# Another order of the calls in the step loops of all engines

### Which function is being tuned?

```python
def attn_layer(x, Wqkv, qs, ksc, Wo):
    q, k, v = split_heads(x @ Wqkv)
    q, k = l2norm(q) * qs, l2norm(k) * ksc
    q = q * cos * scale + rotate_half(q) * sin * scale
    k = k * cos / scale + rotate_half(k) * sin / scale
    return local_attention(q, k, v) @ Wo          # softmax over at most 33 keys

def ffn_layer(x, g, bln, W1, b1, W2, b2):
    a, gate = split((layernorm(x) * g + bln) @ W1 + b1)
    return a * gelu(gate) @ W2 + b2

x = x + linear_attention(layernorm(x))
for stack in (ffn_stack, attention_b, ffn_stack):     # ffn_stack: six layers, below
    x = x + stack(layernorm(x))
# ffn_stack: x = attn_layer(shift_tokens(x)) + x; x = ffn_layer(shift_tokens(x)) + x
```

### Which lines change?

The operations are the same; their order in the loops of TensorE (first loop), ScalarE, VectorE and GpSimd (last) is another. The loops also begin at another point of the cycle: calls that stood at the end of a step with `step` now stand at the beginning of the next with `step - 1`, which alone alters no order, and one more step is run for them. Within the cycle these change their place: on TensorE the gates between the stacks; on ScalarE `exps(…, 1)`, `outputs(…, 0)`, `drain_qk(…, 0)`, `drain_qk(…, 3)` and, for the one layer without a feed-forward part, `take_qk`; on VectorE `transpose_weights(…, 1)`, `sum_squares(…, 2)` and `(…, 3)`, `turn(…, 2)`, `add_attention` and calls between the stacks. `qk_root` becomes ten calls, and some of its steps stand around other work. On GpSimd only the beginning of the cycle differs.

```diff
-STEPS = range(UNITS + 2)
+STEPS = range(UNITS + 3)
...
             for step in STEPS:
+                scores_mask(step - 1, 1)
+                scores(step - 1, 1)
+                ffn_out(step - 2)
+                between_stacks(step - 2, 0)
+                between_stacks(step - 2, 1)
+                between_stacks(step - 2, 2)
                 between_stacks(step - 2, 3)
                 between_stacks(step - 2, 4)
                 project_qk(step, 0)
                 project_qk(step, 1)
                 project_qk(step, 2)
                 values(step - 1, 0)
+                between_stacks(step - 2, 5)
                 project_qk(step, 3)
-                between_stacks(step - 2, 5)
                 values(step - 1, 1)
                 out_proj(step - 1, 0)
                 out_proj(step - 1, 1)
                 ffn_hidden(step - 1, 1)
                 transpose_qk(step, 3)
                 ffn_hidden(step - 1, 0)
-                scores_mask(step, 1)
-                scores(step, 1)
-                ffn_out(step - 1)
-                between_stacks(step - 1, 0)
-                between_stacks(step - 1, 1)
-                between_stacks(step - 1, 2)
...
             for step in STEPS:
+                place_before(step - 2, 1)
+                take_qk(step - 1, 1)
+                take_qk(step - 1, 2)
+                outputs(step - 2, 0)
+                take_qk(step - 1, 3)
+                take_squares(step - 1, 3)
+                outputs(step - 2, 1)
+                set_mid(step - 2)
+                drain_qk(step - 1, 0)
+                between_stacks(step - 3, 2)
+                mid_squares(step - 2)
+                drain_qk(step - 1, 1)
+                drain_qk(step - 1, 2)
+                take_v(step - 1, 0)
+                gelu(step - 2, 0)
+                drain_qk(step - 1, 3)
+                gelu(step - 2, 1)
+                gelu(step - 2, 2)
+                exps(step - 1, 0)
+                set_next(step - 2)
+                between_stacks(step - 2, 0)
+                exps(step - 1, 1)
                 take_v(step - 1, 1)
                 between_stacks(step - 2, 1)
-                exps(step - 1, 1)
                 take_squares(step, 0)
                 take_squares(step, 1)
                 place_before(step - 1, 0)
+                take_squares(step, 2)
                 take_qk(step, 0)
-                take_squares(step, 2)
-                take_qk(step, 1)
-                place_before(step - 1, 1)
-                take_qk(step, 2)
-                take_squares(step, 3)
-                outputs(step - 1, 0)
-                between_stacks(step - 2, 2)
-                outputs(step - 1, 1)
-                set_mid(step - 1)
-                mid_squares(step - 1)
-                take_qk(step, 3)
-                drain_qk(step, 0)
-                drain_qk(step, 1)
-                drain_qk(step, 2)
-                take_v(step, 0)
-                gelu(step - 1, 0)
-                gelu(step - 1, 1)
-                drain_qk(step, 3)
-                gelu(step - 1, 2)
-                exps(step, 0)
-                set_next(step - 1)
-                between_stacks(step - 1, 0)
...
                                   ALU.add).then_inc(summed, 1)
 
             @for_units(FFN_UNITS)
-            def qk_root(n, g):
+            def qk_root(n, g, i):
 
                 r = ffn_unit(n)
-                at, steps = QK_STEPS * r, rn_steps[g]
+                steps = rn_steps[g]
                 x, gg, t = rn_x[g], rn_g[g], rn_t[g]
                 y, u = rn[:, H * g:H * (g + 1)], rn_u[:, H * g:H * (g + 1)]
-                dve.wait_ge(summed, 4 * r + 2 * g + 2)
-
-                wait(dve, rot_done, 4 * (r - 1) + 2 * g + 2)
-                if g == 0:
-                    wait(dve, tp_drained, TP * n)
+                if i == 0:
+                    dve.wait_ge(summed, 4 * r + 2 * g + 2)
+                    if g == 0:
+                        wait(dve, tp_drained, TP * n)
+                    else:
+                        wait(dve, exped, 2 * n - 1)
+                    dve.tensor_scalar(x, ssq[:, H * g:H * (g + 1)], 1e-24, None, ALU.max).then_inc(steps, 1)
+                    return
+                dve.wait_ge(steps, QK_STEPS * r + i)
+                if i == 1:
+
+                    wait(dve, rot_done, 4 * (r - 1) + 2 * g + 2)
+                    guess(x, y).then_inc(steps, 1)
+                elif i in (2, 5):
+                    dve.tensor_tensor(gg, x, y, ALU.mult).then_inc(steps, 1)
...
                 else:
-                    wait(dve, exped, 2 * n - 1)
-                dve.tensor_scalar(x, ssq[:, H * g:H * (g + 1)], 1e-24, None, ALU.max).then_inc(steps, 1)
-                dve.wait_ge(steps, at + 1)
-                guess(x, y).then_inc(steps, 1)
-                dve.wait_ge(steps, at + 2)
-                dve.tensor_tensor(gg, x, y, ALU.mult).then_inc(steps, 1)
...
-                dve.wait_ge(steps, at + 9)
-                cubic_end(gg, y).then_inc(steps, 1)
+                    cubic_end(gg, y).then_inc(steps, 1)
 
...
             for step in STEPS:
+                scores_max(step - 1, 1)
+                scores_less_max(step - 1, 1)
+                between_stacks(step - 2, 0)
+                between_stacks(step - 2, 2)
+                weight_sums(step - 1, 0)
+                between_stacks(step - 2, 1)
+                between_stacks(step - 2, 3)
+                invert_sums(step - 1, 0)
+                between_stacks(step - 2, 4)
                 weight_sums(step - 1, 1)
                 invert_sums(step - 1, 1)
                 between_stacks(step - 2, 5)
                 transpose_weights(step - 1, 0)
                 turn(step, 0)
+                transpose_weights(step - 1, 1)
                 sum_squares(step, 0)
-                transpose_weights(step - 1, 1)
                 sum_squares(step, 1)
+                turn(step, 1)
+                qk_root(step, 0, 0)
+                qk_root(step, 0, 1)
+                qk_root(step, 0, 2)
+                sum_squares(step, 2)
+                qk_root(step, 0, 3)
+                qk_root(step, 0, 4)
+                qk_root(step, 0, 5)
+                qk_root(step, 0, 6)
+                qk_root(step, 0, 7)
+                qk_root(step, 0, 8)
+                qk_root(step, 0, 9)
+                sum_squares(step, 3)
+                qk_root(step, 1, 0)
+                turn(step, 2)
+                qk_root(step, 1, 1)
+                qk_root(step, 1, 2)
+                qk_root(step, 1, 3)
                 between_stacks(step - 2, 6)
-                turn(step, 1)
-                qk_root(step, 0)
-                sum_squares(step, 2)
-                sum_squares(step, 3)
-                turn(step, 2)
-                qk_root(step, 1)
+                qk_root(step, 1, 4)
+                qk_root(step, 1, 5)
+                qk_root(step, 1, 6)
+                qk_root(step, 1, 7)
+                qk_root(step, 1, 8)
+                qk_root(step, 1, 9)
+                add_attention(step - 1)
                 turn(step, 3)
                 mid_root(step - 1, 0)
                 mid_root(step - 1, 1)
                 mid_root(step - 1, 2)
+                between_stacks(step - 2, 7)
                 mid_root(step - 1, 3)
                 mid_root(step - 1, 4)
                 mid_root(step - 1, 5)
                 mid_keep(step - 1)
                 ffn_scale(step - 1)
-                between_stacks(step - 2, 7)
                 ffn_offset(step - 1)
                 scores_max(step, 0)
-                add_attention(step - 1)
                 scores_less_max(step, 0)
                 ffn_gated(step - 1, 0)
                 ffn_gated(step - 1, 1)
                 ffn_gated(step - 1, 2)
-                scores_max(step, 1)
-                scores_less_max(step, 1)
-                between_stacks(step - 1, 0)
-                between_stacks(step - 1, 2)
-                between_stacks(step - 1, 1)
-                weight_sums(step, 0)
-                between_stacks(step - 1, 3)
-                between_stacks(step - 1, 4)
-                invert_sums(step, 0)
...
             for step in STEPS:
+                place_own(step - 2, 1)
+                turn_add(step - 1, 0)
+                turn_add(step - 1, 1)
+                turn_norm(step - 1, 0)
+                turn_norm(step - 1, 1)
+                turn_add(step - 1, 2)
+                turn_norm(step - 1, 2)
+                turn_add(step - 1, 3)
+                turn_norm(step - 1, 3)
+                normalise(step - 1, 0)
+                normalise(step - 1, 1)
                 place_own(step - 1, 0)
-                place_own(step - 1, 1)
-                turn_add(step, 0)
-                turn_add(step, 1)
-                turn_norm(step, 0)
-                turn_norm(step, 1)
-                turn_add(step, 2)
-                turn_norm(step, 2)
-                turn_add(step, 3)
-                turn_norm(step, 3)
```

(32 more changed lines are left out.)

### Where does the old version spend its time?

One profiled execution on the slowest core, in us unless ns is written; L12 is line 12 of the kernel. 1 busy time (PEld: TensorE's weight loads), 2 busy tenths in 40 slices (PEclk: granted clock), 3 DMA queues, 4 the chain that ended last, 5 costly groups with the idle time before them and its releaser, 6 DMA issues.

```text
span 665.4 us, 14285 instructions; the slowest of 8 cores (657.9 to 665.4 us)
## 1 busy us (share of the span) xinstructions
PE 541.4 (81%) x5020; PEld 367.9 (55%) x5020; DVE 489.4 (74%) x1323; ACT 431.6 (65%) x852; POOL 368.4 (55%) x471
## 2 busy tenths in 40 slices
PE   4687898889878978986957878988988798789866
PEld 3434565556556755654735535755655565557555
DVE  2368788878888888795253788787788878888852
ACT  1035876776787768764645657668767876787672
POOL 7156458546755775582030855665576558556730
PEclk9978999898999999997969989889999998999887
DMA  8401022031111220220201111220220312100000
GB/s 260 172 1 62 4 70 92 1 97 64 32 68 64 65 97 1 65 64 1 97 1 64 47 53 63 65 97 1 89 73 1 97 65 65 35 0 2 1 5 4
DMA packets 6118, 36.76 MB, mean 55 GB/s; under 512 B 672, under 2 KB 928, under 8 KB 2592
## 3 DMA queue, kind: packets, MB, share of 16 engines
q1 hardware_dynamic: 6048, 35.86, 16.4%
HBM read 35.73 MB, written 0.13 MB: 54 GB/s over the span
## 4 chain that ended last, share of the span: by engine, by line
PE 55%; DVE 26%; issue 9%; ACT 7%; POOL 2%; DMA 1%; DVEq 0%; ACTq 0%; POOLq 0%
PE sc L462 8%; DVE turned L975 8%; PE pj L410 7%; PE tp L436 6%; PE pj L423 5%; PE mm L515 5%; DVE ssq L930 4%; PE mm L541 3%; PE mm L529 3%; PE pv L529 2%; PE mm L364 2%; DVE sums L998 2%; PE pv L492 2%; PE sc L492 2%; DVE prT L1020 2%
## 5 line engine op out<-in xcount | busy, mean ns | idle before, releaser
L1188 POOL TENSOR_TENSOR pr<-pr,rs 128x512 f32<-128x512 f32 x52 | 54.0, 1042 | 217.3 <-DVE rs L1012 217.3
L410 PE MATMUL pj<-attn_w,x_in 128*128 128x512 f32 x192 | 112.8, 693 | 67.1 <-DVE turned L975 46.5
L1214 POOL TENSOR_TENSOR rot<-turned 128x512 f32<-128x512 f32 x96 | 121.0, 1270 | 25.5 <-DVE turned L975 22.0
L975 DVE TENSOR_TENSOR turned<-pj,tabs 128x1024 f32<-128x1024 f32 x96 | 116.2, 1210 | 4.0 <-ACT sq L673 4.0
L1223 POOL TENSOR_TENSOR rot<-rot,rn 128x512 f32<-128x512 f32 x96 | 99.0, 1042 | 18.5 <-DVE rn L830 14.2
L673 ACT ACTIVATE sq<-pj 128x512 f32<-128x512 f32 x96 | 57.2, 597 | 75.0 <-PE pj L410 66.9
L410 PEld LDWEIGHTS pj<-attn_w,x_in 128*128 128x128 f32 x192 | 33.6, 207 | 111.9 <-DVE turned L975 73.8
L1201 POOL COPY dense<-prT 32x256 f32<-32x256 f32 x208 | 81.8, 393 | 12.8 <-DVE prT L1020 2.1
L716 ACT ACTIVATE dense<-prT 32x256 f32<-32x256 f32 x156 | 64.5, 414 | 7.6 <-DVE prT L1020 5.5
L696 ACT ACTIVATE kT<-tp 64x512 f32<-64x512 f32 x104 | 61.2, 589 | 7.0 <-PE tp L436 5.7
L930 DVE TENSOR_REDUCE ssq<-sq 128x8 f32<-128x512 f32 x96 | 62.7, 667 | 3.9 <-ACT sq L673 3.8
(11 more groups left out here) (159 smaller groups left out, 990.6 us busy)
## 6 DMA issues: line engine op xcount, KB each, us to landing
attn_w<-attn_w SPq DMA_DIRECT2D x26, 1024.0 KB, 5.5
ffn_w<-ffn_w SPq DMA_DIRECT2D x12, 533.0 KB, 3.7
late_sb<-late SPq DMA_DIRECT2D x1, 1547.5 KB, 9.0
early_sb<-early SPq DMA_DIRECT2D x1, 321.0 KB, 3.5
out<-out_sb SPq DMA_DIRECT2D x2, 64.0 KB, 1.5
```

The source lines that it names most:

```text
L410: pe.matmul(pj[j % 2][:, :], x, w_qk(layer)[:, j * 512:(j + 1) * 512], start=True, stop=True).then_inc(pj_filled, 1)
L975: dve.tensor_tensor(turned[:, j, :, :].rearrange("p k (h c) -> p k h c", c=DH), by_head(pj[j % 2][:, :]).unsqueeze(1).to_broadcast([128, 2 ...
L1214: pool.tensor_tensor(dst, by_cos, by_sin[:, :, ::-1, :], ALU.add).then_inc(added, 1)
```

### How fast was the old version?

| | before |
|---|---|
| time, median of 3 (us) | 670.44 |
| the three runs (us) | 670.33, 670.44, 706.29 |
| profiled execution (us) | 667.29 |
| its span (us) | 665.4 |
| PE busy | 541.4 (81%) |
| DVE busy | 489.4 (74%) |
| ACT busy | 431.6 (65%) |
| POOL busy | 368.4 (55%) |
| chain that ended last, by engine | PE 55%, DVE 26%, issue 9%, ACT 7%, POOL 2% |
| mean granted clock, slowest core | 0.942 |

### What was expected?

TensorE was taken as nearly always busy except at a step's head, where it waits 1.80 us. Terms of 12, 2.5 and 1 to 2 us gave about 16 (654.5 us); with 3 for the clock, 652 us, range 641 to 663.

### Faster or slower?

The kernel now needs 2.7% less time.

| | before | after |
|---|---|---|
| time, median (us) | 670.38 (4 runs) | 650.20 (4 runs) |
| ratio after to before | | 0.9726, 95% interval 0.9681 to 0.9770 |
| profiled execution (us), its span | 667.29, 665.4 | 650.02, 647.0 |
| PE, DVE, ACT, POOL busy | 541.4, 489.4, 431.6, 368.4 | 534.4, 487.7, 439.3, 369.7 |
| mean granted clock of the eight cores | 0.942 to 0.959 | 0.957 to 0.965 |

What follows compares the result with a forecast made beforehand.

Steps and rivals of the forecast that it cites:

- The wait that was removed: Head of a step: `exps(…, 1)` ahead of `take_v(…, 1)` takes about 0.50 us out of the chain in 24 steps, 12 us.
- The values do not become the new limit.: GpSimd's normalising and placing start 0.5 us earlier; delayed `v` costs the second projection only some 0.1 us, inside the idle 1.80.
- The outputs drawn ahead: `outputs(…, 0)` ahead of the fourth squares removes the output projection's wait of 0.21 us in 12 steps: 2.5 us.
- The split roots: Interleaved root steps, with the earlier first and fourth drains, move work whose waits end elsewhere: 1 to 2 us together.
- The strongest way to no gain: Root steps split by a 0.67 us sum of squares delay GpSimd's norms; transposes wait, giving back 0.3 us a step: 662 us.
- The clock: Head with some 0.6 us less idle avoids a few clock falls, each about 1.6 us of TensorE's time: 3 us, estimated.

### Why was the prediction right?

The main cause of the 2.7% is the swap on ScalarE at the head of a step: `exps(…, 1)` now runs ahead of `take_v(…, 1)`. With that swap alone in the kernel before, the ratio was 0.9805 (0.9750 to 0.9859); with the whole change it was 0.9726 (0.9681 to 0.9770). With the whole change but this swap it was 0.9900 (0.9852 to 0.9948). The counts here are of inner steps, the ten full steps in each of the two stacks, so 20 on a core and 160 on the eight; a step over half a microsecond longer than the median of its kind is called disturbed. The swap works in two ways. It takes 0.35 us out of each step that places weights over the tile's edge and 0.49 us out of each other step, and with it alone no inner step is disturbed any more, where falls of TensorE's clock had lengthened 29 of 160 before.

- **The wait that was removed.** The prediction read from the chain that VectorE's sum waits for `x_in`, then `v`, then `exps`, and that the swap takes 0.50 us out. The sum came 0.48 us earlier, as forecast. The 12 us were too much: they were 0.50 us times 24 steps, and with the swap alone 10*0.35 + 10*0.49 = 8.4 us were measured in the 20 inner steps. Outside those the whole change gained nothing that shows: the mean span of the eight cores fell by 14.0 us (660.6 to 646.6), of which 10.2 are the shorter inner steps and 4.1 their disturbances.
- **"The values do not become the new limit."** In the steps with weights over the tile's edge this failed, and this is where 0.14 us a step went. `v` came later, so the second projection waited 0.80 us to load its weights, against 0.31 before, and the wait behind it shrank by 0.73 us (1.80 to 1.07) instead of the 0.6 forecast. ScalarE's second squares and its placing of the weights came later with it, and the weighted values then waited 0.47 us for that placing, where they had not waited before. With the swap alone the chain of waits ran through just these operations.
- **The outputs drawn ahead.** The forecast of 2.5 us took a wait of 0.21 us for a gain of 0.21 us. The wait was there in undisturbed steps too, and this move alone removed it, but took only 0.05 us out of a step, 0.5 us in ten, and the time did not move (ratio 1.0026, 0.9997 to 1.0054). A step without edge weights had two paths of nearly the same length: one through these outputs, one through VectorE's roots.
- **The split roots.** They were given a share of 1 to 2 us, with the words that the waits of the work they move "end elsewhere". VectorE's new loop alone changed nothing (ratio 0.9995, steps 22.42 and 22.26 us). Together with the earlier outputs it shortened the steps without edge weights from 22.26 to 22.10 us, 1.6 us in ten steps. The sum of both terms, 3.5 to 4.5 us, was thus about twice too high or more. The strongest way to no gain, split roots that hold up GpSimd's norms, did not show.
- **The clock.** It was given 3 us without a row for it, and brought 8.3 us on the slowest core, and about 3 us on the middle one; a fall cost 0.9 to 1.5 us, not 1.6. Two matmuls of 384 columns in the idle head, which leave the undisturbed steps as they are, took all the falls in inner steps away and gave 1% (ratio 0.9902, 0.9863 to 0.9941). The idle head is thus what lets the clock fall there; with 1.07 us of waiting instead of 1.80 it fell in no inner step. It is not the whole account, as the last paragraph of this section shows.

The steps' terms came out lower than forecast (10.2 us of 16) and the clock's higher (8.3 of 3). The two misses nearly cancel, so 652 us lay close to 650.20 partly by luck.

The Trainium skill's page "TensorE: Matmul & The Clock Gate", in "Part 1: The HAM clock gate", says that the default state is throttled and that activity releases it, and that the window in which activity is looked at runs free of the kernel. The first agrees with the filled head. The second would account for falls in different steps on cores with the same program, 2 to 7 of 20 in one execution of the kernel before, but no run here shows such a window.

What stays open: with everything but the swap, and with the earlier outputs and VectorE's loop together, the wait at the head is as long as before (1.80 us), yet only 15 and 17 of 160 steps were disturbed; with the earlier outputs alone there were 43. Each count is from one execution, but the core spans of all executions behind the ratios tell more. Their mean is 660.4 and 660.5 us for the kernel before (11 and 18 executions, on two chips) and 660.7 with the earlier outputs alone (8 executions), so over its executions the falls cost that kernel about as much as before. It is 657.4 with both moves (9) and 656.0 with everything but the swap (4). The shorter steps explain 1.6 and 2.0 us of the 3.1 and 4.4 us gained, and the remaining 1.5 and 2.4 us are, as an estimate, what fewer falls gave. So falls also grow rarer with an unchanged head, when something else in the step gets shorter; why, no run here shows.

### What carries over to other kernels?

Look at what else stands between the last wait and the engine that everything waits for: an operation of the same length that nobody needs yet, ahead of the one that is needed, costs its full time in every step. Measure a step in an undisturbed place and count the disturbed ones apart, for a gain in the first can bring one in the second. And before a wait is multiplied by the number of steps, check that no second path of the same length runs beside it.

### What did the runs show of the hardware?

Useless matmuls made the kernel faster. With 1.45 us of them at the head of a step, where TensorE had waited 1.80 us, the kernel took 659.55 us against 666.77 us of the kernel before on the same chip, and the granted clock stayed at 1.00 (2.4 GHz) through the inner steps. Before, it fell behind some heads, to 0.60 over one stretch of 3 us and to 0.50 (1.2 GHz) over another. Three stretches of the kernel before:

```profile
144.00:147.00 3.00, 2.11 (x9) 1.00 0.32 81
147.00:150.00 3.00, 1.20 (x3) 1.00 0.26 101
...
441.00:444.00 3.00, 2.95 (x12) 0.50 0.00 0
```

The first two come just ahead of the fall to 0.60: TensorE was busy for 2.11 and 1.20 of 3 us. In the kernel with the added matmuls the two stretches from a head on had 2.20 and 2.43, in the kernel after 2.11 and 1.45, and the clock stayed up behind both. A fall lengthened a step of the kernel before by 0.9 to 1.5 us.
